# Query norms folded into the softmax's exponential, key scaling and layer norm moved from VectorE to GpSimd, in a two-stage attention kernel

### What does this kernel compute?

```python
def shift_token(t):            # second half of the features comes from the token before
    t1, t2 = jnp.split(t, 2, axis=-1)
    t2 = jnp.pad(t2, ((0, 0), (1, 0), (0, 0)))[:, :-1]
    return jnp.concatenate([t1, t2], axis=-1)

def l2norm(t):
    return t / jnp.clip(jnp.linalg.norm(t, axis=-1, keepdims=True), 1e-12)

def _layer(x, wqkv, qs, ksc, wo, lg, lb, w1, b1, w2, b2):      # 8 heads of 64, window 64
    q, k, v = jnp.split(shift_token(x) @ wqkv, 3, axis=-1)     # then split into heads
    q = l2norm(q) * qs
    k = l2norm(k) * ksc
    q, k = rotary_xpos(q, k)               # q * cos * scale + rotate_half(q) * sin * scale
    # local_attention: each window of 64 queries sees its own window and the one before
    sim = jnp.einsum('bhwid,bhwjd->bhwij', q * QK_SCALE, k)
    attn = softmax(jnp.where(mask, -jnp.finfo(sim.dtype).max, sim))
    x = x + (attn @ v) @ wo
    h = shift_token(x)
    h = (h - h.mean(-1)) / jnp.sqrt(h.var(-1) + 1e-05) * lg + lb
    a, g = jnp.split(h @ w1 + b1, 2, axis=-1)
    return x + (a * gelu(g)) @ w2 + b2
```

### What was edited?

- Queries are no longer scaled. The scores come from unscaled queries; the bias step leaves the plain row maximum in column 1 of `rn`, beside the inverse norm in column 0 and a constant -1 in column 2. A new step `fold` multiplies the three columns, for the four heads of one half of a unit, and the exponential takes the inverse norm as its scale and the product as its bias, per row.
- The keys' scaling and the layer norm's `normalise` move from VectorE to GpSimd; GpSimd's scaling of the queries goes.
- In the inverse root the second reciprocal is taken on one column (16 or 18 numbers) in place of four copies (64 or 72); a constant column of 0.25 in the product before it makes up for the four copies. `rn` has four buffers in place of two.
- The lists of all engines in the second stage are in another order, GpSimd's, VectorE's, TensorE's, ScalarE's and the DMA queue's; PAIRS ends at 14 in place of 19.

The diff, cut to its core (the lists of GpSimd and VectorE are shown, those of TensorE and ScalarE cut to their first half):

```diff
     if i == 2:
-        return dve.tensor_reduce(work[:, :, 3], work[:, :, 0:2], AX.X, ALU.mult)
+        return dve.tensor_reduce(work[:, :, 4], work[:, :, 0:2], AX.X, ALU.mult)
     if i == 3:
-        return dve.reciprocal(work[:, :, 3], work[:, :, 3])
+        return dve.reciprocal(work[:, :, 4], work[:, :, 4])
     if i == 4:
-        return dve.tensor_reduce(work[:, :, 2], work[:, :, 0:4:3], AX.X, ALU.add)
+        return dve.tensor_reduce(work[:, :, 2], work[:, :, 0:5:4], AX.X, ALU.add)
     if i == 5:
-        return dve.tensor_reduce(work[:, :, 7], work[:, :, 1:3], AX.X, ALU.mult)
+        return dve.tensor_reduce(work[:, :, 5], work[:, :, 1:4], AX.X, ALU.mult)
     if i == 6:
-        return dve.reciprocal(work[:, :, 3:7], work[:, :, 7:8].broadcast_to([P, work.shape[1], 4]))
-    return dve.tensor_reduce(rn, work[:, :, 2:7], AX.X, ALU.add)
+        return dve.reciprocal(work[:, :, 5], work[:, :, 5])
+    return dve.tensor_reduce(rn, work[:, :, 2:6:3], AX.X, ALU.add)
...
-    root = sb("root", [P, 2 * FH + NB, 8])
-    rn = sb("rn", [P, 2, 2 * FH + NB])
+    root = sb("root", [P, 2 * FH + NB, 6])
+    rn = sb("rn", [P, 4, 2 * FH + NB, 3])
...
-            def scale_queries(n):
-                if not 0 <= n < U:
-                    return
-                pool.wait_ge(q_rotated, n + 1)
+            def scale_keys(n):
+                if not 0 <= n < U:
+                    return
+                pool.wait_ge(k_rotated, n + 1)
                 pool.wait_ge(rn_stepped, root_steps(n + 1))
-                v = heads(q_raw[:, n % 2])
-                nc.gpsimd.tensor_tensor(v, v, rn[:, n % 2, 0:FH].rearrange("p (h o) -> p h o", o=1)
-                                        .broadcast_to([P, FH, DH]), ALU.mult).then_inc(q_scaled, 1)
+                v = heads(k_raw[:, n % 2])
+                nc.gpsimd.tensor_tensor(v, v, rn[:, n % 4, FH:2 * FH, 0:1].broadcast_to([P, FH, DH]), ALU.mult)\
+                    .then_inc(k_scaled, 1)
+            def normalise(m):
+                if not 0 <= m < M:
+                    return
+                t, r = NB * m % TILES, m % 2
+                n = NB * (m + 2) + 1
+                pool.wait_ge(rn_stepped, root_steps(n + 1))
+                if m >= 2:
+                    pool.wait_ge(xs_turned, m - 1)
+                for i in range(NB):
+                    ins = nc.gpsimd.tensor_scalar(xs[:, r, i, :], XH[:, t + i, :], mv[:, r, i, 0:1],
+                                                  rn[:, n % 4, 2 * FH + i, 0:1], ALU.subtract, ALU.mult)
+                ins.then_inc(xs_ready, 1)
...
             for K in PAIRS:
+                rotate_queries(2 * K - 1)
+                scale_keys(2 * K - 1)
+                normalise(K - 3)
+                cosine_keys(2 * K)
+                cosine_queries(2 * K)
+                rotate_queries(2 * K)
+                scale_probs(2 * K - 2, 0)
+                rotate_keys(2 * K)
+                scale_probs(2 * K - 2, 1)
+                scale_keys(2 * K)
+                cosine_keys(2 * K + 1)
+                cosine_queries(2 * K + 1)
+                scale_probs(2 * K - 1, 0)
+                rotate_keys(2 * K + 1)
                 scale_probs(2 * K - 1, 1)
-                rotate_queries(2 * K + 1)
-                rotate_keys(2 * K + 1)
-                scale_probs(2 * K, 0)
-                cosine_keys(2 * K + 2)
-                scale_queries(2 * K + 1)
-                scale_probs(2 * K, 1)
-                cosine_queries(2 * K + 2)
-                rotate_queries(2 * K + 2)
                 add_input(K - 2)
-                rotate_keys(2 * K + 2)
-                scale_queries(2 * K + 2)
-                cosine_queries(2 * K + 3)
-                scale_probs(2 * K + 1, 0)
-                cosine_keys(2 * K + 3)
...
-                pe.wait_ge(q_scaled, n + 1)
+                pe.wait_ge(q_rotated, n + 1)
...
             for K in PAIRS:
+                turn_tokens(2 * K - 1)
+                turn_normed(K - 4)
+                turn_queries(2 * K - 3)
+                project_out(2 * K - 5)
+                hidden(K - 4, 0)
+                scores(2 * K - 3)
+                project_queries(2 * K - 1)
+                project_keys(2 * K - 1)
+                turn_probs(2 * K - 4, 0)
+                hidden(K - 4, 1)
+                hidden(K - 4, 2)
+                turn_probs(2 * K - 4, 1)
+                turn_queries(2 * K - 2)
                 mix(2 * K - 4)
-                turn_queries(2 * K - 2)
                 down(K - 4)
...
             def exponential(n, h):
                 if not 0 <= n < U:
                     return
+                act.wait_ge(folded, 2 * n + h + 1)
                 for p in range(FPAIR):
-                    act.wait_ge(biased_done, 2 * FPAIR * n + FPAIR * h + p + 1)
                     nc.scalar.activation(prob[:, n % 2, h, p, :], biased[:, n % 2, h, p, :], ACT.Exp,
-                                         bias=negmax[:, n % 2, h, p:p + 1], scale=-1.0,
+                                         bias=shift[:, n % 2, h, p:p + 1], scale=rn[:, n % 4, 2 * p + h, 0:1],
                                          accum_out=sums[:, n % 2, h, p:p + 1]).then_inc(exp_done, 1)
...
             for K in PAIRS:
+                take_tokens(2 * K - 2)
+                take_values(2 * K - 3)
+                copy_queries(2 * K - 2)
+                square_queries(2 * K - 2)
+                copy_keys(2 * K - 2)
+                square_keys(2 * K - 2)
+                exponential(2 * K - 4, 0)
+                take_mixed(2 * K - 5)
+                take_values(2 * K - 2)
+                take_tokens(2 * K - 1)
+                affine(K - 4)
+                take_queries(2 * K - 3)
+                exponential(2 * K - 4, 1)
+                gelu(K - 4, 0)
                 copy_queries(2 * K - 1)
...
                         out=biased[:, n % 2, h, p, :], in0=s_ps[:, h, p * P:(p + 1) * P], in1=mask[:, min(j, 1), :],
-                        scale=-1.0, scalar=-LOW, op0=ALU.add, op1=ALU.min,
-                        accum_out=negmax[:, n % 2, h, p:p + 1]).then_inc(biased_done, 1)
+                        scale=1.0, scalar=LOW, op0=ALU.add, op1=ALU.max,
+                        accum_out=rn[:, n % 4, 2 * p + h, 1:2]).then_inc(biased_done, 1)
+            def fold(n, h):
+                if not 0 <= n < U:
+                    return
+                dve.wait_ge(biased_done, 2 * FPAIR * n + FPAIR * (h + 1))
+                dve.wait_ge(rn_stepped, root_steps(n + 1))
+                nc.vector.tensor_reduce(shift[:, n % 2, h, :], rn[:, n % 4, h:FH:2, :], AX.X, ALU.mult)\
+                    .then_inc(folded, 1)
...
-                if i == ROOT_STEPS - 1 and n >= 2:
-                    dve.wait_ge(q_scaled, n - 1)
-                root_step(nc.vector, root[:, 0:g, :], rn[:, n % 2, 0:g], i).then_inc(rn_stepped, 1)
+                if i == ROOT_STEPS - 1 and n >= 4:
+                    dve.wait_ge(exp_done, 2 * FPAIR * (n - 3))
+                    dve.wait_ge(k_scaled, n - 3)
+                    if m is not None and m >= 2:
+                        dve.wait_ge(xs_ready, m - 1)
+                root_step(nc.vector, root[:, 0:g, :], rn[:, n % 4, 0:g, 0], i).then_inc(rn_stepped, 1)
...
             for K in PAIRS:
+                invert_norms(2 * K - 3, 5)
+                fold(2 * K - 4, 0)
+                invert_norms(2 * K - 3, 6)
+                take_probs(2 * K - 5, 1)
+                invert_norms(2 * K - 3, 7)
+                sine_queries(2 * K - 2)
+                sine_keys(2 * K - 2)
+                bias(2 * K - 4, 1)
+                sum_keys(2 * K - 2)
+                add_attention(2 * K - 6)
+                fold(2 * K - 4, 1)
                 take_keys(2 * K - 3)
-                invert_norms(2 * K - 2, 4)
+                sum_queries(2 * K - 2)
+                split_tokens(2 * K - 1)
+                add_attention(2 * K - 5)
+                invert_norms(2 * K - 2, 0)
+                invert_sums(2 * K - 4, 0)
+                for i in range(1, 6):
+                    invert_norms(2 * K - 2, i)
+                bias(2 * K - 3, 0)
+                invert_norms(2 * K - 2, 6)
+                invert_sums(2 * K - 4, 1)
                 gated(K - 4, 0)
-                invert_norms(2 * K - 2, 5)
+                invert_norms(2 * K - 2, 7)
+                fold(2 * K - 3, 0)
+                take_probs(2 * K - 4, 0)
+                statistics(K - 3)
+                sine_queries(2 * K - 1)
                 take_probs(2 * K - 4, 1)
                 gated(K - 4, 1)
-                invert_norms(2 * K - 2, 6)
-                statistics(K - 3)
-                invert_norms(2 * K - 2, 7)
-                sine_queries(2 * K - 1)
-                bias(2 * K - 3, 0)
+                gated(K - 4, 2)
+                bias(2 * K - 3, 1)
+                sine_keys(2 * K - 1)
+                invert_sums(2 * K - 3, 0)
+                fold(2 * K - 3, 1)
                 sum_queries(2 * K - 1)
```

(95 more changed lines are left out.)

### What did one profiled run look like?

One profiled execution on the slowest core, in us unless ns is written; L12 is line 12 of the kernel. 1 busy time (PEld: TensorE's weight loads), 2 busy tenths in 40 slices (PEclk: granted clock), 3 DMA queues, 4 the chain that ended last, 5 costly groups with the idle time before them and its releaser, 6 DMA issues. The chain is left out here.

```text
span 476.8 us, 9477 instructions; the slowest of 8 cores (472.3 to 476.8 us)
## 1 busy us (share of the span) xinstructions
PE 421.4 (88%) x3032; PEld 261.9 (55%) x3032; DVE 338.4 (71%) x1193; ACT 314.8 (66%) x825; POOL 143.5 (30%) x133
## 2 busy tenths in 40 slices
PE   0999999999999999999998477869898999898766
PEld 0335445445445465545465255648676777777654
DVE  4267555666665655677752978888999999998741
ACT  1687667667767565757741356857988889897631
POOL 0000004000000000000000558777778787787300
PEclk9999999999999999999999568897999999999987
DMA  7102322112111011101100021020101202020010
GB/s 214 50 3 76 76 59 49 39 27 53 34 27 44 14 35 44 46 14 33 45 24 22 1 45 24 7 51 13 34 20 29 52 7 56 3 45 19 7 34 22
DMA packets 22017, 17.87 MB, mean 37 GB/s; under 512 B 11300, under 2 KB 16336, under 8 KB 21968
## 3 DMA queue, kind: packets, MB, share of 16 engines
q1 hardware_dynamic: 21968, 17.26, 14.2%
HBM read 11.94 MB, written 0.59 MB: 26 GB/s over the span
## 5 line engine op out<-in xcount | busy, mean ns | idle before, releaser
L409 ACT ACTIVATE prob<-biased,negmax 128x512 f32<-128x512 f32 x128 | 91.3, 714 | 46.2 <-DVE negmax L478 45.9
L478 DVE CUSTOM_DVE_ANT_0 biased<-sc_ps,dist 128x512 f32<-128x512 f32 x128 | 81.1, 687 | 36.3 <-PE sc_ps L238 36.3
L249 PEld LDWEIGHTS pt_ps<-ident,prob 128*128 128x128 f32 x512 | 57.0, 141 | 43.3 <-issue 22.3
L488 DVE COPY PT<-pt_ps 128x512 f32<-128x512 f32 x64 | 44.2, 691 | 49.8 <-PE pt_ps L249 49.8
L249 PE MATMUL pt_ps<-ident,prob 128*128 128x128 f32 x512 | 68.7, 277 | 1.3 <-ACT PT L417 1.3
L238 PE MATMUL sc_ps<-kT,qT 64*128 64x512 f32 x256 | 64.7, 617 | 0.0
L266 PE MATMUL o_ps<-PT,V 128*64 128x512 f32 x256 | 62.2, 605 | 0.0
L1187 ACT ACTIVATE w_prob<-w_biased,w_negmax 128x128 f32<-128x128 f32 x128 | 49.9, 397 | 16.1 <-DVE w_negmax L1297 16.1
L786 POOL MEMSET w_kT<- 128x512 f32 x1 | 0.5, 524 | 185.3 <-POOLq L170 185.3
L417 ACT ACTIVATE PT<-pt_ps 128x512 f32<-128x512 f32 x64 | 38.0, 594 | 22.2 <-PE pt_ps L249 22.1
L841 POOL TENSOR_TENSOR w_prob<-w_prob,w_rinv 128x512 f32<-128x512 f32 x32 | 36.3, 1133 | 41.4 <-DVE w_rinv L1306 41.4
(11 more groups left out here) (156 smaller groups left out, 875.6 us busy)
## 6 DMA issues: line engine op xcount, KB each, us to landing
Rs<-r_rows SPq DMA_DIRECT2D x32, 128.0 KB, 3.0
w_V_even<-w_V SPq DMA_DIRECT2D x28, 128.0 KB, 2.3
thirds<-in_L_ffn_wqkv_dram SPq DMA_DIRECT2D x6, 256.0 KB, 3.4
r_rows<-rinvT SPq DMA_DIRECT2D x64, 1.0 KB
l_rope<-in_c_rope_dram SPq DMA_DIRECT2D x2, 512.0 KB, 5.3
l_w<-in_L_ffn_w_dram SPq DMA_DIRECT2D x2, 341.0 KB
X<-in_x_dram SPq DMA_DIRECT2D x2, 256.0 KB, 3.8
wqkv<-in_L_attn_Wq_dram SPq DMA_DIRECT2D x1, 512.0 KB, 5.2
```

The source lines that it names most:

```text
L249: ins = nc.tensor.transpose(pt_ps[:, h, q * P:(q + 1) * P], prob[:, g % 2, NT * h + q, k * P:(k + 1) * P], ident[:])
L409: nc.scalar.activation(prob[:, g % 2, i, :], biased[:, n % BIASED, :], ACT.Exp, bias=negmax[:, n:n + 1], scale=-1.0, accum_out=sums[:, g, ...
L478: nc.vector.tensor_tensor_reduce(out=biased[:, n % BIASED, :], in0=sc_ps[:, n % SC_BANKS, :], in1=dist[:, c:c + S], scale=slope(head), sca ...
L488: nc.vector.tensor_copy(PT[:, 1, n % PTN, :], pt_ps[:, 1, :]).then_inc(pt_copied[1], 1)
```

### What were the times without the change?

| | before |
|---|---|
| time, median of 3 runs | 478.95 us (478.3 to 480.66) |
| profiled execution: its time, span of its slowest core | 478.58 us, 476.8 us |
| spans of the 8 cores | 472.3 to 476.8 us |
| busy over the span: TensorE, VectorE, ScalarE, GpSimd | 421.4, 338.4, 314.8, 143.5 us |
| second stage's operations | from about 285 us on, the first ones overlapping the end of stage one |

### Did it help?

The edit hardly moved the run time (+0.39%).

The kernel after takes 481.13 us (median of 16 runs, 479.97 to 484.19) against 479.04 us of the kernel before in the same comparison. The ratio is 1.0039, 95% interval 1.0021 to 1.0057: slower by 0.4%, a small loss clear of the noise, where a gain of 10 us was forecast. The time lies 0.1 us above the forecast's range.

A forecast was written before the change was run, and what follows sets the result against it. VectorE was taken to set the second stage's steady pace, with ScalarE and TensorE the next limit. Five pairs at 1.7 us give 8.5 us, filling and draining 1.5: 478.95 - 10 = 469 us, range 460 to 481.

The forecast's parts named there:

- VectorE loses 2.4 us of work in each pair: Second stage, steady stretch: scalings, normalisations and reciprocals take 3.1 us per pair off VectorE, folds add 0.7; 21.2 busy becomes 18.8.
- ScalarE isn't lengthened and holds 19.4 us a pair: Steady pairs of the second stage: ScalarE about 19.4 us and TensorE 19.2, neither shortened, become the next limit.
- The pair therefore falls by 1.7 us, to the next engine's busy time: Steady stretch: a pair of 21.5 us gains about 1.7 us, not 2.4; some five pairs give 8.5 us.
- Filling and draining give 1.5 us net: Outside the steady pairs: shorter query chains give a little, the exponential's wait for biases and fold takes some back; 1.5 us gain.
- The strongest way to the other side: At each pair's start TensorE waits behind GpSimd's normalisation, ScalarE behind the fold; 1 us lost in eight pairs makes 487 us.
- Range and chances: Whole kernel: 469 us predicted, range 460 to 481; faster 0.70, same 0.12, slower 0.18.

### Why was the prediction wrong?

The main cause of the loss: the change freed VectorE as forecast, but it gave the exponential on ScalarE a scale of one number per row, and this alone lengthened each exponential from 0.397 to 0.490 us, 1.5 us for the 16 of a pair, a term that the forecast had at nothing. With the constant scale put back, and all else as in the change, the kernel took 476.2 us in place of 481.1, which is 0.7% under the kernel before where the change is 0.4% over it; in the kernel before, the per-row scale alone cost 6 us (486.4). (The constant scale leaves the queries' norm out, so it is a measurement and no remedy.)

A second cost is about as large: VectorE's layer norm statistics stand so early in the new list that VectorE halts for a transfer while the pipeline fills. The kernel before halts there too (2.1 us, 2.7 after), so this doesn't make the change slower than before; it is gain that the new order left lying. With the statistics moved 5 us down the list and the per-row scale kept, the kernel took 476.3 us; with both together 471.3, 10 us under the kernel after. That is most of the 12 us between the forecast of 469 and the measured time, but it came in other places than forecast: of the 1.7 us that each steady pair was to gain, the constant scale brought 0.5 and both together 0.65. The rest came from the filling and the drain, so that 471.3 lies near 469 is luck and doesn't bear out the forecast's sum.

- *VectorE loses 2.4 us of work in each pair.* Right: between 345 and 425 us it is busy 70.65 us in place of 78.88, which is 2.2 us for a pair of 21.5. The folds, the small products of row maximum, inverse norm and -1, cost 0.15 us each and the narrow reciprocal 0.25, about what was estimated (0.17 and 0.26).
- *ScalarE isn't lengthened and holds 19.4 us a pair.* This is the step that failed. The prediction carried ScalarE's 19.4 us over from the kernel before and gave the exponential's new operand, which the diff shows, no price. Between 345 and 425 us ScalarE went from 69.91 to 74.53 us busy, 1.2 us more for a pair, and the chain of waits of the kernel after stays on ScalarE through a whole pair of 21.3 us, but for about 1 us of TensorE's query projection. The page "ScalarE: Activation LUTs" of the Trainium skill, section "What ACT_TABLE_LOAD costs", gives the price: each per-partition pointer operand adds about 93 ns to an activation. The trace agrees, with 397 against 490 ns, and 392 against 486 in the medians; by that page's figure, 16 x 0.093 us would have stood in the sum as an estimate of 1.5 us a pair.
- *The pair therefore falls by 1.7 us, to the next engine's busy time.* This step failed too. Nothing of it came: four pairs took 86.0 us after and 86.1 before. And even without the long exponential and without the early statistics a pair took 20.85 us, 0.7 us less than before, while no engine was over 93% busy. The limit there was not the next engine's busy time: the chain of waits goes through the in-order lists of four engines (GpSimd's normalisation, TensorE's MLP, ScalarE's table load and exponentials, VectorE's sums) and is back at its start after 20.85 us. This is read from that kernel's trace; no run shortened a link of the chain.
- *Filling and draining give 1.5 us net.* They lost 2.9. Up to the first addition of an MLP's result, the filling, the kernel gained 1.6 us, and with the later statistics it gained 5.3 (338.1 us in place of 343.4). In the kernel after, VectorE waited 2.7 us for the transfer that the first pair's statistics need, and from 315 to 320 us ScalarE was busy for 1.0 us of 5 and TensorE's granted clock was 0.74, a mean between its two levels, after TensorE had been busy for 3.2 of the 5 us before. The drain, the last three pairs, grew from 41.8 to 46.3 us. About 1.1 us of it went with the constant scale and 2.4 with both changes; some 2 us are left that no run here isolates. The granted clock from 450 to 455 us, 1.00 on all cores before, is 0.55 to 0.82 after; in the 20 us ahead of it TensorE was busy for 14.7 us after and for 16.9 before (slowest cores). Whether that lower clock is what lengthened the drain was not tested.
- *The strongest way to the other side: TensorE halts for GpSimd's normalisation and ScalarE for the fold, 1 us in each of eight pairs.* Not what happened: ScalarE waited 0.4 us in all for the fold between 340 and 420 us, and TensorE's halt for the normalised tokens is not among that stretch's longer waits. What turned the small gain into a loss was an instruction that became longer, and it was not among the cases weighed.
- *Range and chances.* 460 to 481 ended 0.1 us below the median, and no change or slower had 0.30 together. Where VectorE, ScalarE and TensorE stand within a few per cent of each other, a term forgotten on one of them can turn the outcome, as it did here.

Not settled: how much the new order costs or gives as such. With the moved operations put into the old lists (keys' scaling in the place of the queries', the layer norm behind it) the kernel took 527 us; TensorE stood for up to 5 us a time in front of the normalised tokens, 15 us in the 90 us that were read. Whether that is the whole loss wasn't tested, and it is the cost of that placing, not of the old order. Nor was the new order run with the keys' scaling or the layer norm back on VectorE, so what GpSimd's longer list costs in the chain stays open.

### What carries over to other kernels?

When an operation is folded into another instruction's operand, price that instruction anew: a scale read per row makes another instruction than a constant scale, and 128 of them cost 5 to 6 us in these two orders. When the leading engine is relieved, the gain can be bounded before the next engine is full, by a loop that runs through several in-order lists (20.85 us a pair here, with no engine over 93% busy); it is read from a chain of waits that repeats itself every period. And an operation that waits for a transfer is worth trying later in its list, as far as its readers allow: moving one such line gave 4.8 us here, most of it while the pipeline filled.

### What was not expected of the hardware?

- The per-row scale's price hides only in part behind a busier engine: in the kernel before, with VectorE 98% busy, 11.9 us of longer exponentials (128 x 0.093) raised the time by 6.1.
- Two costs that looked like two limits side by side, of which one alone would stay hidden, added up within the noise: 4.9 and 4.8 us singly, 9.9 together. They acted for the most part in different stretches: the scale cost 1.5 us in the filling, 2.0 in four steady pairs and 1.1 in the drain, the early statistics 3.7 us in the filling and 0.7 behind it.
- The layer norm's two halves cost VectorE 1.32 us together in the steady stretch of the kernel before (at 394.37, with GpSimd at work) and 0.59 us in its drain (at 453.09, with GpSimd idle); GpSimd takes 1.57 us for them in the kernel after. No run here tells why VectorE's time differs.
